# Building a dense adjacency in an on-chip graph layer: windows of 128 edges per 4 destinations, and one-hots compared 18 groups at a time

## What was changed

The group becomes 4 destinations instead of 32, and a group takes one run of 128 edges instead of 6 columns of 128. The edges are loaded as rows of 128 that begin every 32 edges (so every edge is loaded about four times). For each group the row to start from is found by comparing and summing, and the row's contents are picked by products of a one-hot of rows with the edges' fields on TensorE; no register, window copy or table is left, and GpSimd has no part in the build. VectorE then writes the two one-hots of 18 groups in two instructions, one of 18 x 80 and one of 18 x 128 elements, in which each group's value is read again and again (an inner step of 0). The values are stored doubled (pair_u, pair_a), of which only the first of each pair is read. TensorE makes one product of 80 columns per group, 630 of them, and ScalarE stores six groups at a time. The loops become straight code. The weights' loads no longer wait for the transposes.

```diff
-    G, CAP = 32, 6
-    UG = 4
-    NG = UG * (-(-N // (UG * G)))
-    BA = 3
+    G, GR = 4, 32
+    UG, SU = 6, 3
+    BG = UG * SU
+    NG = BG * (-(-N // (BG * G)))
+    NU = NG // UG
     ND = NG * G
-    COMB = NT * G
-    CB = COMB // 2
+    US = NT * G
...
+    ER = (E - P) // GR + 2
+    EB = -(-ER // P)
+    NGP = -(-NG // 64) * 64
+    HG = NGP // 2
...
@@ SyncE @@
-                sp.dma_start(raw_[:, 0:full_b, :], e[0:full_b * P * P].rearrange("(b p e) -> p b e", p=P, e=P)) \
+                sp.dma_start(raw_[:, 0:EB - 1, :], bass.AP(e.tensor, e.offset, [[GR, P], [GR * P, EB - 1], [1, P]])) \
...
-                if l == 0:
-                    sp.wait_ge(S["fields_tr"], 9)
@@ GpSimd @@
-            with pool.Fori(0, NG // UG) as j:
-                for b in range(UG):
...
@@ ScalarE @@
-            with act.Fori(0, NG // UG - 1) as j:
-                for b in range(UG):
-                    store(j * UG + b, b, True)
...
+            for n in range(NU):
+                act.wait_ge(S["counts_done"], n + 1)
+                nc.scalar.copy(AT[:, :, n * UG * G:(n + 1) * UG * G].rearrange("p s (g d) -> p s g d", d=G),
+                               ps[n % 4][:, 0:UG * US].rearrange("p (g s d) -> p s g d", g=UG, s=NT)) \
+                    .then_inc(S["counts_stored"], 1)
@@ VectorE, while the keys and values are made @@
+            def rows_below():
...
                 for b in range(EB):
-                    nc.vector.tensor_scalar(less[:, b, :], iota_first, first[:, b:b + 1], None, ALU.is_gt) \
+                    nc.vector.tensor_scalar(less[:, b, :], begin[:, :], first[:, b:b + 1], None, ALU.is_gt) \
                         .then_inc(S["less_done"], 1)
...
+            def start_rows():
+                dve.wait_ge(S["starts_sum"], 1)
...
+                for b in range(EB):
+                    nc.vector.tensor_scalar(less[:, b, :], start[:, :], row_no[:, b:b + 1], None, ALU.is_equal) \
+                        .then_inc(S["row_hot"], 1)
+
+            def window_pairs():
+                dve.wait_ge(S["fields_done"], 3)
...
@@ @@
+                if t == 6:
+                    rows_below()
+                if t == 7:
+                    source_fields()
                 if t == 8:
-                    pair_field()
-                if t == 10:
-                    source_and_group_fields()
-                if t == 11:
-                    starts_below()
-                if t == FT + 2:
-                    starts_and_table()
+                    other_fields()
+                if t == ST + 2:
+                    start_rows()
+                if t == FT + 4:
+                    window_pairs()
@@ VectorE, the build @@
-            with dve.Fori(0, NG // UG) as j:
-                for b in range(UG):
-                    g = j * UG + b
-                    dve.wait_ge(S["bval_ready"], g + 1)
-                    dve.wait_ge(S["counts_done"], g + 1)
...
+            dve.wait_ge(S["pair_ready"], 4)
+            for n in range(NG // BG):
+                if n >= 2:
+                    dve.wait_ge(S["counts_done"], (n - 1) * SU)
+                g_ = slice(n * BG, (n + 1) * BG)
+                for hot, iota, pair, w in ((onehot_u, iota_u, pair_u, US), (onehot_a, iota_a, pair_a, P)):
+                    nc.vector.tensor_tensor(hot[:, n % 2], iota[:, :].unsqueeze(1).to_broadcast([P, BG, w]),
+                                            pair[:, g_, 0:1].to_broadcast([P, BG, w]),
+                                            ALU.is_equal).then_inc(S["hot_ready"], 1)
@@ TensorE, among the 20 tiles of keys and values (ST, FT = 8, 12) @@
+                if t == ST:
+                    pe.wait_ge(S["less_done"], EB)
+                    for h in range(2):
+                        for b in range(EB):
+                            ins = nc.tensor.matmul(ps[h][:, 0:HG], ones_h[:, :], less[:, b, h * HG:(h + 1) * HG],
+                                                   start=(b == 0), stop=(b == EB - 1))
+                    ins.then_inc(S["starts_sum"], 1)
                 if t == FT:
...
+                    pe.wait_ge(S["row_hot"], EB)
+                    pe.wait_ge(S["edge_fields"], 8)
+                    for bank, f in ((0, edge_u), (4, edge_a), (6, edge_g)):
+                        for h in range(2):
+                            for b in range(EB):
+                                ins = nc.tensor.matmul(ps[bank + h][:, 0:HG], f[:, b, :],
+                                                       less[:, b, h * HG:(h + 1) * HG],
+                                                       start=(b == 0), stop=(b == EB - 1))
+                        ins.then_inc(S["fields_done"], 1)
@@ TensorE, the build @@
+            for n in range(NU):
+                if n % SU == 0:
+                    pe.wait_ge(S["hot_ready"], 2 * (n // SU + 1))
+                if n >= 4:
+                    pe.wait_ge(S["counts_stored"], n - 3)
+                for i in range(UG):
+                    g = n % SU * UG + i
+                    ins = nc.tensor.matmul(ps[n % 4][:, i * US:(i + 1) * US], onehot_a[:, n // SU % 2, g, :],
+                                           onehot_u[:, n // SU % 2, g, :], start=True, stop=True)
+                ins.then_inc(S["counts_done"], 1)
```

More of the change, by code:

```diff
@@ L49, in graph_layer_kernel @@
     LAYERS = 3
-    G, CAP = 32, 6
-    UG = 4
-    NG = UG * (-(-N // (UG * G)))
-    BA = 3
+    G, GR = 4, 32
[3 more added lines that the diff above has]
+    NU = NG // UG
     ND = NG * G
-    COMB = NT * G
-    CB = COMB // 2
+    US = NT * G
     ET = -(-E // P)
-    EB = -(-ET // P)
     EL = E - (ET - 1) * P
-    ETP = ET + CAP + 1
+    ER = (E - P) // GR + 2
+    EB = -(-ER // P)
+    NGP = -(-NG // 64) * 64
+    HG = NGP // 2
     CW = 512
@@ L167, in build @@
             return rz[:, cut2[0] - n32:cut2[0]]
[L169 to L194, removed]
@@ L196, in graph_layer_kernel @@
-        wd32 = Wd[:, :, :, :].rearrange("p a k n -> p (a k n)")
[L197 to L202, removed]
@@ L203, in graph_layer_kernel @@
-        fields2 = wd32[:, EB * P:2 * EB * P].rearrange("p (b e) -> p b e", b=EB)
+        onehot_u = build(2 * BG * US // 2).bitcast(FP16).rearrange("p (b g n) -> p b g n", b=2, g=BG)
+        onehot_a = build(2 * BG * P // 2).bitcast(FP16).rearrange("p (b g n) -> p b g n", b=2, g=BG)
+        iota_u = sb("iota_u", [P, US], FP16)
+        iota_a = sb("iota_a", [P, P], FP16)
+        group = sb("group", [P, NGP], FP16)
+        begin = sb("begin", [P, NGP], FP16)
+        row_no = sb("row_no", [P, EB], F32)
@@ new lines, in graph_layer_kernel @@
+        first = sb("first", [P, EB], F32)
+        start = begin
+        inside = sb("inside", [P, NGP], FP16)
+        pair_u = sb("pair_u", [P, NGP, 2], FP16)
+        pair_a = sb("pair_a", [P, NGP, 2], FP16)
+        squares = sb("squares", [P, KH * D], F32)
+        iota_i = early(NGP).bitcast(I32)
+        sraw, draw, f_i, f_j = (early(EB * P).bitcast(I32).rearrange("p (b e) -> p b e", b=EB) for _ in range(4))
+        edge_g = early(EB * P // 2).bitcast(FP16).rearrange("p (b e) -> p b e", b=EB)
@@ L206, in graph_layer_kernel @@
+        assert cut[0] <= NT * ND // 2
+        y1 = EB * NGP // 2
+        less = yp32[:, 0:y1].bitcast(FP16).rearrange("p (b g) -> p b g", b=EB)
+        edge_u = yp32[:, y1:y1 + EB * P // 2].bitcast(FP16).rearrange("p (b e) -> p b e", b=EB)
+        edge_a = yp32[:, y1 + EB * P // 2:y1 + EB * P].bitcast(FP16).rearrange("p (b e) -> p b e", b=EB)
+        wd32 = Wd[:, :, :, :].rearrange("p a k n -> p (a k n)")
         xg = at32[:, 0:(L + 1) * 3 * GW].rearrange("p (t n) -> p t n", t=L + 1)
@@ L241, in graph_layer_kernel @@
         att_done att_copied att_bn att_stats att_std att_rstd att_n att_added bf_added
-        raw_set dve_step first_ready less_done starts_sum starts_done fields_tr table_done
-        fields_f
-        window_set match_ready bval_ready ohu_ready away_done oha_ready counts_done counts_stored
+        raw_set dve_step first_ready less_done starts_sum start_lo start_ready row_hot edge_fields fields_done
+        inside_ready pair_ready hot_ready counts_done counts_stored
         cnt_done inv_a inv_done some_done
@@ L264, in graph_layer_kernel @@
         XT = -(-(NT - 1) // (LAYERS + 1))
-        FT = 13
+        ST, FT = 8, 12
         block = ctx.enter_context(nc.Block())
@@ L348, in _ @@
             for raw_, e in ((sraw, src), (draw, dst)):
-                full_b = (ET - 1) // P
-                sp.dma_start(raw_[:, 0:full_b, :], e[0:full_b * P * P].rearrange("(b p e) -> p b e", p=P, e=P)) \
+                rows = (EB - 1) * P
+                sp.dma_start(raw_[:, 0:EB - 1, :], bass.AP(e.tensor, e.offset, [[GR, P], [GR * P, EB - 1], [1, P]])) \
                     .then_inc(S["edges_loaded"], 16)
-                rest = ET - 1 - full_b * P
-                sp.dma_start(raw_[0:rest, full_b, :],
-                             e[full_b * P * P:(ET - 1) * P].rearrange("(p e) -> p e", e=P)) \
```

(172 more changed lines are left out.)

## The program it belongs to

```python
src = jnp.concatenate([_s, _d, _loop])      # 20000 + 20000 + 2500 edges
dst = jnp.concatenate([_d, _s, _loop])
_o = jnp.argsort(dst, stable=True)          # sorted by destination
src, dst = src[_o], dst[_o]

def _edge_conv(x, src, dst, W, b):
    xi = x[dst]
    xj = x[src]
    m = jnp.concatenate([xi, xj - xi], axis=-1) @ W + b
    s = jax.ops.segment_sum(m, dst, num_segments=N)
    cnt = jax.ops.segment_sum(jnp.ones((dst.shape[0],), m.dtype), dst, num_segments=N)
    return s / jnp.maximum(cnt, 1.0)[:, None]

xn = _layernorm(x)
for W, b in ((W0, b0), (W1, b1), (W2, b2)):
    h = jax.nn.relu(_edge_conv(h, src, dst, W, b))          # h starts as xn
# ... cat of xn and the three h @ Wf + bf, plus attention, plus the recurrent layer
```

## The kernel as it stood

| | before |
|---|---|
| measured time, median of 3 runs | 1600.81 us (1598.53 to 1601.23) |
| the profiled execution's own time, its span | 1598.5 us |
| TensorE busy | 1425.4 us (89%) |
| VectorE busy | 893.9 us (56%) |
| ScalarE busy | 573.1 us (36%) |
| GpSimd busy | 158.3 us (10%) |

### Its profile

One profiled execution on the slowest core, in us unless ns is written; L12 is line 12 of the kernel. 1 busy time (PEld: TensorE's weight loads), 2 busy tenths in 40 slices (PEclk: granted clock), 3 DMA queues, 4 the chain that ended last, 5 costly groups with the idle time before them and its releaser, 6 DMA issues.

```text
span 1598.5 us, 38781 instructions
## 1 busy us (share of the span) xinstructions
PE 1425.4 (89%) x13438; PEld 1032.1 (65%) x13438; DVE 893.9 (56%) x3041; ACT 573.1 (36%) x2036; POOL 158.3 (10%) x359
## 2 busy tenths in 40 slices
PE   5888866666799999999998999999999999999997
PEld 2465334433344444444456699999999999999995
DVE  5576888888463322241243366666655555555555
ACT  2343377777200110020004744444433333333331
POOL 0030166666100000000000000000000000000000
PEclk9889999999999999999999955555565666656665
DMA  3100000000000000000001000000000000000001
GB/s 106 40 1 1 14 0 0 0 0 0 1 1 1 7 7 0 0 1 0 0 0 40 1 0 0 0 1 0 0 1 2 0 0 0 0 1 0 0 0 66
DMA packets 12727, 11.63 MB, mean 7 GB/s; under 512 B 2148, under 2 KB 12420, under 8 KB 12676
## 3 DMA queue, kind: packets, MB, share of 16 engines
q1 hardware_dynamic: 12676, 10.97, 2.2%
HBM read 8.41 MB, written 2.56 MB: 7 GB/s over the span
## 4 chain that ended last, share of the span: by engine, by line
PE 63%; DVE 14%; POOL 8%; issue 7%; ACT 6%; POOLq 3%; DMA 0%; DVEq 0%; ACTq 0%
PE bank L1376 16%; PE bank L1320 15%; PE bank L1388 12%; PE bank L1141 9%; POOL work L453 4%; DVE Yp L1069 3%; PE bank L1364 3%; PE bank L1340 3%; ACT Yp L651 2%; POOL work L449 2%; POOLq L444 2%; ACT Yp L642 2%; PE bank L1264 1%; PE bank L1218 1%; DVE Yp L1075 1%
## 5 line engine op out<-in xcount | busy, mean ns | idle before, releaser
L1376 PE MATMUL bank<-AT,ident 128*128 (+1 forms) x1878 | 437.4, 399 | 1.2 <-DVE AT L1049 1.2
L1376 PEld LDWEIGHTS bank<-AT,ident 128*128 128x128 f32 x1878 | 387.8, 300 | 1.7 <-DVE AT L1049 1.7
L1388 PE MATMUL bank<-Yp,rz 128*128 128x32 f16 x5952 | 296.2, 189 | 26.1 <-DVE Yp L1075 19.0
L1388 PEld LDWEIGHTS bank<-Yp,rz 128*128 128x128 f16 x5952 | 278.9, 107 | 44.8 <-DVE Yp L1075 29.7
L1320 PE MATMUL bank<-AT,Yp 128*128 (+1 forms) x1200 | 261.5, 379 | 7.5 <-issue 3.6
L1320 PEld LDWEIGHTS bank<-AT,Yp 128*128 (+1 forms) x1200 | 117.1, 98 | 153.6 <-issue 15.6
L1069 DVE TENSOR_TENSOR_SCAN Yp<-Yp 128x128 f32<-128x128 f32 x312 | 132.6, 425 | 142.9 <-ACT Yp L645 133.1
L642 ACT ACTIVATE Yp<-bank 128x64 f32<-128x64 f32 x312 | 71.4, 229 | 313.7 <-PE bank L1388 313.7
L1388 PE MATMUL bank<-Yp,Wd 128*128 128x32 f16 x2208 | 175.4, 186 | 0.0
L1388 PEld LDWEIGHTS bank<-Yp,Wd 128*128 128x128 f16 x2208 | 150.2, 105 | 0.0
L921 DVE TENSOR_SCALAR rz<-iota_u,work 128x640 f16<-128x640 f16 x480 | 148.8, 380 | 0.0
(11 more groups left out here) (194 smaller groups left out, 1541.4 us busy)
## 6 DMA issues: line engine op xcount, KB each, us to landing
out<-X SPq DMA_DIRECT2D x4, 512.0 KB
X<-in_x SPq DMA_DIRECT2D x3, 640.0 KB, 6.0
Wcat<-in_L_gnn_Wf SPq DMA_DIRECT2D x4, 256.0 KB, 3.1
AT<-in_L_mix_Wqkv SPq DMA_DIRECT2D x1, 768.0 KB, 8.4
Wcat<-in_L_gnn_W SPq DMA_DIRECT2D x3, 256.0 KB, 2.8
Wd<-in_L_gnn_W SPq DMA_DIRECT2D x3, 256.0 KB, 4.2
X<-in_x SPq DMA_DIRECT2D x1, 512.0 KB, 8.4
out<-X SPq DMA_DIRECT2D x1, 384.0 KB
```

The lines of the kernel that those rows point to most:

```text
L1376: nc.tensor.matmul(ps[2 * g + u % 2][:, 0:GW], ident[:, :], row[:, g * GW:(g + 1) * GW], start=True, stop=False, skip_group_check=True)
L1388: ins = nc.tensor.matmul(bank[:, o:o + CH], w[:, k, col(b)], h[:, u % 2, k * CH:(k + 1) * CH], start=False, stop=last and k == KH - 1, ski ...
```

## Measured

| | before | after |
|---|---|---|
| time, median of 4 runs | 1599.67 us | 54,263.42 us |
| ratio, 95% interval | | 33.92 (33.87 to 33.97) |
| profiled execution's span | 1598.5 us | 54,272.0 us |

The changed kernel is 34 times slower, 52.7 ms more. From the page of the kernel after: busy times; the shares of the chain; three costly groups (line, engine, operation, operands, count, then busy us and mean ns of one, then idle time before them and its releaser).

What follows compares the result with a forecast made beforehand. The prediction took VectorE's compares to pace the new build, with TensorE and ScalarE hidden under them. Build -71, choice of rows +16, lower clock +3: 1600.8 us becomes 1549 us, range 1526 to 1570.

Steps and rivals of the forecast that it cites:

- The strongest way to end slower: In the build: repeated reads stretch VectorE's compares to 275 us, kernel about 1675 us; chance of ending slower 0.04.
- The compares: In the build on VectorE: 1.67 and 2.57 us, 4.24 us per batch, 148 us for 35 batches.
- The repeated value: In the build's compares: keeps them at about 1.05 ns per element and 155 ns fixed, fp16 or not.
- That rate: In the build's compares: two fp16 elements per step instead, kernel about 1485 us; no separate chance given.
- The build: Between the last product before it and its own last: 152 us instead of 222.6, 71 less.
- TensorE's products and ScalarE's stores: In the build: 18 products and three stores per batch should hide under VectorE's compares.
- The choice of rows: Earlier, where TensorE makes keys and values: 16 us lost, including an estimated 5 us of products waiting for VectorE.
- The lower clock: In the build: TensorE idles through half of each batch and may get a lower granted clock, 3 us.

## Afterwards

### Why the prediction was wrong

**Main cause.** The changed kernel took 54,263 us because it built a wrong adjacency matrix, saw that its counts did not add up to the number of edges, and did the convolutions edge tile by edge tile instead: 6,660 tiles of 128 edges at 7.9 us each on average (54,263 us, less the 1,534 us that it takes with a right matrix, by 6,660). The change pads its row table with 82 rows of zeros where it had padded with 1 << 20. The start row of a group is a count of rows with a smaller first destination, so the zeros are counted, and the window of every group but the first begins 82 rows too late. With 4096 in those rows instead of 0, and nothing else altered, the kernel took 1534.1 us; with the zeros kept and 83 instead of 1 taken from the count, 1534.3 us. The kernel before, made to refuse its matrix, took 54,620 us: the path makes the loss, not the new build.

**The step that failed.** The sum took durations off and put durations on along one path through the program, and took it for granted that the program would still go that way. The flag that chooses between the matrix and the edges is set from the total of the degrees, just behind the stage that the change rewrites, and nothing in the prediction asked whether the new stage would still set it to 1. The strongest way to end slower was named as compares stretched to 275 us in total, a kernel of 1,675 us; they were not stretched at all, and took 148.7 us where 148 had been forecast. No row of the trace before could show the path over the edge tiles, since it had not run; the code could, by two lines read together, the fill and the comparison.

**What the sum said of the stages held.**

- The compares were put at 1.67 and 2.57 us, 148 us in 35 batches, from two-input operations on 256 and 512 elements. They took 1.67 and 2.58 us, 148.7 us by their durations. But the sum laid them end to end, and each began about 0.1 us before the one ahead of it had ended: all 70 were done in 141.3 us.
- The repeated value was expected to hold them at the rate of 32-bit operands, which is so: read as pairs of equal neighbours they took 0.90 and 1.35 us and the kernel 71 us less. (That rate had been priced at about 1485 us for the kernel; its own terms add up to about 1480.) The Trainium skill says, on the page "VectorE: DVE Perf Modes" in "What auto-detection actually checks", that two-input operations on 16-bit data go at twice the rate if every tensor has a step of 1 or -1; the 2.55 against 1.35 us for 2,304 elements agree.
- The build was to take 152 us instead of 222.6; from the last product ahead of it to the degrees there were 144.9 us, 7 less, which is the overlap of the compares. TensorE's products and ScalarE's stores do hide under them.
- The choice of rows was to cost 16 us earlier, with about 5 us of waits of TensorE for VectorE. The stage behind it began 15.8 us later in the changed kernel's profile, and 12.0 to 17.9 us later in three other profiles with the same work up to there; TensorE waited 4.2 us. With that work moved to earlier tiles these waits were gone and the kernel took 6.3 us less.
- The lower clock was put at 3 us. It fell to half during the build (0.51 granted from 203 to 345 us of the kernel with 4096 in the rows), and the degrees behind it took 23.1 instead of 21.8 us: 1.3 us.
- The convolutions had no term, and became 5.4 us shorter (412.4 to 407.0 us), since the matrix has 40 columns fewer: the last chunk alone is 1.6 us shorter in each of the three.

With the padding mended the time was 1534.1 us, within the range given (1526 to 1570) and 15 us under the forecast of 1549. Two terms make most of the 15: the 7 us by which the compares overlap and the 5.4 us of the convolutions.

### What to carry to other kernels

Before durations are added up, look for what can send the program another way: a flag, a check with a fallback, a loop that ends on data. Follow the values that set it through the changed code, the padding above all, since a fill that suits one use (here presumably a product, which wants no large number; that was not tried) can be wrong for another (a count of smaller ones). On VectorE the two-input compare that read one 16-bit element again and again took nearly twice as long as the one that read a pair of equal neighbours (2.55 against 1.35 us for 2,304 elements), so here it paid to store the value doubled and to read both.

### What the runs showed of the hardware that was not expected

Two stages in which TensorE was busy for about the same share got different clocks. In the kernel before it was busy for 65% of the build with products of 320 columns and was granted 0.99 of full speed. With the compares reading pairs it was busy for 63% (46.9 of 74 us) with products of 80 columns and was granted 0.53, near the lower of its two levels (1.2 of 2.4 GHz), after 1.00 during the products just ahead. How much of the 63% is the low clock's own doing, no run shows. Stretch 190 to 413 us of the kernel before (length; busy us and instructions of TensorE, its weight loads, VectorE, ScalarE and GpSimd; TensorE's granted clock; DMA share, GB/s):

```profile
190.00:413.00 223.00, 145.26 (x960) 88.00 (x960) 189.13 (x724) 171.06 (x481) 135.74 (x321) 0.99 0.01 2
```

What decides between the two was not tried here. At half clock 621 products fitted into 46.9 us, 76 ns each, less than the 98 to 196 ns that had been expected from the weight loads. On VectorE consecutive compares overlapped: in the changed kernel 70 of them, whose durations add up to 148.7 us, were done in 141.3 us.
